# A graph attention network on one core: the second pair's residual sum kept in PSUM, the first and last unit rebuilt

## The chip, the cores and the metric

The kernel runs on one core of a Trainium2 chip. The metric is device microseconds (us) of one execution, the median of several; lower is better. TE below is TensorE (PE in the profile), DVE is VectorE, ACT ScalarE, POOL GpSimd and SP SyncE.

## The reference

Sixteen graphs of 512 nodes with 256 features go through three layers and a last residual normalisation. Everything is fp32.

```python
mask = adjacency_matrix + eye > 0
for l in range(3):
    si = x @ attn_w[l, :d];  sj = x @ attn_w[l, d:]
    scores = si[:, :, None] + sj[:, None, :] + attn_b[l]
    scores = where(scores >= 0, scores, 0.2 * scores)
    attn = softmax(where(mask, scores, -inf))
    h = layernorm(x + attn @ x, g1[l], beta1[l])
    ff = gelu(h @ W1[l] + b1[l]) @ W2[l] + b2[l]
    x = layernorm(h + ff, g2[l], beta2[l])
return layernorm(x_in + x)      # without gain and shift
```

## The kernel before, in words

A **unit** is one layer of one graph: 3 x 16 = 48 units, layer by layer. A graph's 512 nodes are four tiles of 128 rows; tiles 0 and 1 are the first **pair**, 2 and 3 the second. Products run at fp32 accuracy: an operand is split in a high part (fp32r) and a low part (the rest), and three matrix products are summed.

The program is pipelined by hand. Each engine runs the same `slot(old, prev, u, v, w)` for i = -2 to 49, with `w` = unit i+2, `v` = i+1, `u` = i, `prev` = i-1 and `old` = i-2. Within a slot each engine has its own fixed order, written out in its `slot`; semaphores alone tie the engines together. What a slot does:

- **w, scores.** DVE: `dots` (L853, L856: s_i and s_j), `scores` (L867, against s_j spread by TE, L750), `shifts` (L875 top, L878 shift). ACT: `mask` (L577, in layer 0), `exps` (L585 leaky relu, L595 exp, two tiles of each in turn), `split_x` (L602). POOL: `self_loops` (L424), `split_x` (L428, x_lo).
- **v, attention.** TE transposes the probabilities (`turn_prob`, L740), ACT and DVE split them (L608, L885), TE aggregates (L767) into two PSUM banks, `ps_acc[0]` for the first pair and `ps_acc[1]` for the second. DVE: `residual1` (L900, y1 = ps_acc * recip + x_res, into SBUF), `moments` (L909, L913), then `affine1` for each pair: two operations L924 (h = (y1 - mean) * g1) and two L929 (h = h * rstd + beta1). The rstd comes from POOL (`rstd_of`: L434 var, L436 rstd). TE transposes h (`turn_h`, L803), ACT and DVE split it (L615, `h_lo` L936).
- **u, feed-forward.** For k = 0 to 7 TE computes a block of the hidden layer (L726), ACT applies gelu (L632) and rounds it (L639, hid_hi), and the low part is taken by DVE (L945) for k = 0, 1, 3, 4, 6, 7 and by POOL (L488) for k = 2 and 5. Then `feed` (L791), one call for each row tile t, sums over k into the same two banks, ps_acc[t // 2], so a bank is free for u only when v's sum has been read from it.
- **prev, second norm.** DVE `residual2` (L956) and moments; POOL `scale2` (L434 to L444); ACT `normalize2` (L649); POOL `affine2` (L467 times g2, L471 plus beta2). POOL also adds b2 to h (`add_b2`, L461). In layer 2 POOL adds the input (`residual3`, L480), DVE takes moments, POOL `scale3`, ACT `normalize3` (L655), and SP stores (L362).

The order around the change: TE's slot ends with feed t = 0, 1, 2, then `turn_h` for both pairs, then feed t = 3. Before, feed t = 0 waits for the first pair's y1 and t = 2 for the second pair's (`y1_set`). On DVE the slot ends with scores and shifts of w, residual1 and moments of v's second pair, `affine1(v, 0)`, `affine1(v, 1)`, `h_lo`. On POOL it ends with hidden_lo for k = 5, rstd_of(v, 0), affine2(prev, 0), rstd_of(v, 1), affine2(prev, 1) and x_lo of w. Weights are split once for each layer (ACT L568, POOL L417).

## Time and profile before

| | |
|---|---|
| runs | 1710.56, 1708.02, 1710.89 us; median 1710.56 us |
| profiled execution | 1709.94 us; its span 1708.2 us, so 1.7 us lie around the span |
| busy share of the span | TE 91%, DVE 82%, ACT 71%, POOL 69% |
| granted TE clock, mean of the span | 0.983 |

The span runs from the first to the last instruction. A busy share is an average over 48 units, an opening, two changes of layer and an ending, which have different limits; so the views by stretch and the engines' timelines say more than it. In a row of a timeline the first number is the start, the second the length of the one or more (x2) operations; square brackets show how long the engine had been idle and what ended that.

### The profile page before, as it was taken

The page shows a single profiled execution, that of the slowest core. Times are in us where ns is not written, and L with a number is a line of the kernel's source. Part 1 is how long each engine was busy: PE and PEld are TensorE (multiplying, and loading weights), DVE is VectorE, ACT ScalarE, POOL GpSimd, SP SyncE. Part 2 cuts the span into 40 slices and gives each one's busy share as a digit, 9 for nine tenths or more (in the row PEclk, how much of TensorE's full clock was granted, in tenths as well). Part 3 has the DMA queues.
Part 4 walks back from the last instruction along what each step waited for, and adds up shares of the span by engine and source line. Part 5 has one row for each costly group of instructions (what it writes and reads, how often), then busy time and mean ns, then how long its engine had stood idle before and what let it go on. Part 6 is the DMA issues. An engine that isn't in the chain of part 4 may idle for free.

```text
span 1708.2 us, 34859 instructions
## 1 busy us (share of the span) xinstructions
...
## 2 busy tenths in 40 slices
...
DMA packets 72924, 137.13 MB, mean 80 GB/s; under 512 B 7200, under 2 KB 44960, under 8 KB 72736
## 3 DMA queue, kind: packets, MB, share of 16 engines
...
## 4 chain that ended last, share of the span: by engine, by line
DVE 38%; PE 25%; issue 24%; POOL 6%; ACT 4%; DVEq 1%; DMA 1%; POOLq 0%; ACTq 0%; SPq 0%
PE ps_acc L791 9%; PE ps_hid L726 8%; DVE score L867 6%; DVE hid_lo L945 5%; PE ps_turn L740 5%; DVE h L924 5%; DVE h L929 4%; DVE dot_junk L853 4%; DVE dot_junk L856 3%; POOL h_b L461 3%; DVE y L900 3%; ACT hid_hi L639 2%; DVE stats L909 2%; PE ps_turn L803 2%; DVE mv L913 2%
## 5 line engine op out<-in xcount | busy, mean ns | idle before, releaser
L791 PE MATMUL ps_acc<-w_hi,hid_hi 128*128 128x256 f32 x1536 | 444.2, 289 | 17.5 <-DVE hid_lo L945 17.3
L791 PE MATMUL ps_acc<-w_lo,hid_hi 128*128 128x256 f32 x1536 | 435.7, 284 | 0.0
L791 PE MATMUL ps_acc<-w_hi,hid_lo 128*128 128x256 f32 x1536 | 434.4, 283 | 0.0
L632 ACT ACTIVATE hid<-ps_hid,b_col 128x512 f32<-128x512 f32 x384 | 263.5, 686 | 196.5 <-PE ps_hid L726 196.5
L726 PE MATMUL ps_hid<-ht_hi,w_hi 128*128 128x512 f32 x768 | 316.5, 412 | 0.0
L791 PEld LDWEIGHTS ps_acc<-w_hi,hid_hi 128*128 128x128 f32 x1536 | 291.1, 190 | 23.1 <-DVE hid_lo L945 23.0
L726 PE MATMUL ps_hid<-ht_hi,w_lo 128*128 128x512 f32 x768 | 305.8, 398 | 0.0
L726 PE MATMUL ps_hid<-ht_lo,w_hi 128*128 128x512 f32 x768 | 304.7, 397 | 0.0
L791 PEld LDWEIGHTS ps_acc<-w_hi,hid_lo 128*128 128x128 f32 x1536 | 293.4, 191 | 0.0
L791 PEld LDWEIGHTS ps_acc<-w_lo,hid_hi 128*128 128x128 f32 x1536 | 292.7, 191 | 0.0
L434 POOL TENSOR_TENSOR var<-mv,eps_t 128x2 f32<-128x2 f32 x224 | 69.5, 310 | 321.8 <-DVE mv L913 321.7
L945 DVE TENSOR_TENSOR hid_lo<-hid,hid_hi 128x512 fp32r<-128x512 f32 x288 | 226.1, 785 | 69.0 <-ACT hid_hi L639 68.5
L639 ACT ACTIVATE hid_hi<-hid 128x512 fp32r<-128x512 f32 x384 | 233.9, 622 | 0.0
L885 DVE TENSOR_TENSOR pt_lo<-ps_turn,pt_hi 128x512 fp32r<-128x512 f32 x192 | 123.9, 686 | 130.1 <-ACT pt_hi L608 129.5
L767 PE MATMUL ps_acc<-x_hi,pt_hi 128*128 128x256 f32 x768 | 216.0, 281 | 1.5 <-DVE pt_lo L885 1.5
L767 PE MATMUL ps_acc<-x_lo,pt_hi 128*128 128x256 f32 x768 | 215.5, 281 | 0.0
L767 PE MATMUL ps_acc<-x_hi,pt_lo 128*128 128x256 f32 x768 | 215.3, 280 | 0.0
L436 POOL TENSOR_TENSOR rstd<-var,neg_half 128x2 f32<-128x2 f32 x224 | 171.6, 766 | 32.5 <-POOL var L434 0.5
L467 POOL TENSOR_TENSOR x_new<-x_new,g_bc 128x256 f32<-128x256 f32 x192 | 176.2, 938 | 1.7 <-ACT x_new L649 1.7
L488 POOL TENSOR_TENSOR hid_lo<-hid,hid_hi 128x512 fp32r<-128x512 f32 x96 | 138.3, 1440 | 55.8 <-ACT hid_hi L639 54.5
L461 POOL TENSOR_TENSOR h_b<-h,b_bc 128x256 f32<-128x256 f32 x192 | 173.7, 934 | 0.0
L726 PEld LDWEIGHTS ps_hid<-ht_hi,w_lo 128*128 128x128 f32 x768 | 145.0, 189 | 34.7
...
## 6 DMA issues: line engine op xcount, KB each, us to landing
...
```

Source lines behind the costliest of these rows:

```text
L436: tt(rstd[:, s], var[:, s], neg_half[:, s], ALU.pow).then_inc(signal, steps(1, of))
L461: tt(h_b2[:, t, :], h[:, t, :], b2_bc[:, u.layer, :], ALU.add).then_inc(h_b2_set, steps(1, NT))
L467: tt(x_new[:, t, :], x_new[:, t, :], g2_bc[:, u.layer, :], ALU.mult)\
L488: tt(hid_lo[:, k, :], hid[:, k % G_RING, :], hid_hi[:, k, :], ALU.subtract)\
L632: nc.scalar.activation(hid[:, k % G_RING, :], ps_hid[k % F1_BANKS][:, :], ACT.Gelu, bias=b1_col[:, u.layer, k:k + 1]).then_inc(hid_set, st ...
L639: nc.scalar.activation(hid_hi[:, k, :], hid[:, k % G_RING, :], ACT.Copy)\
L726: mm = nc.tensor.matmul(ps_hid[k % F1_BANKS][:, :], w[:, d, cols], ht[:, d, :], start=(n == 0), stop=(n == len(terms) - 1))
L767: mm = nc.tensor.matmul(ps_acc[pair][:, half * D:(half + 1) * D], p[:, jt, cols], xs[:, jt, :], start=(n == 0), stop=(n == len(terms) - 1))
L791: mm = nc.tensor.matmul(ps_acc[pair][:, half * D:(half + 1) * D], g[:, k, cols], w[:, k, :], start=(n == 0), stop=(n == len(terms) - 1))
L867: v_.tensor_tensor_reduce(score[:, t, :], ps_sj[:, :], no_edge[:, t, :], 1.0, LOWEST, ALU.subtract, ALU.max, row_max[:, t:t + 1])\
L885: v_.tensor_tensor(pt_lo[:, jt, :], ps_turn[jt % 2][:, :], pt_hi[:, jt, :], ALU.subtract)\
L945: v_.tensor_tensor(hid_lo[:, k, :], hid[:, k % G_RING, :], hid_hi[:, k, :], ALU.subtract)\
```

## The change

1. The second pair's y1 stays in PSUM: `residual1(v, 1)` writes back into ps_acc[1], the statistics are read from there, `affine1(v, 1)` centres in place in PSUM and writes only its end result, h, to SBUF. `affine1` now runs the second pair first; the first pair is computed as before. So feed t = 2 now waits for two finished tiles of h, `turn_h(0)` for all four and `add_b2` for all four.
2. DVE: residual1 and moments of v's second pair stand before w's last scores and shifts.
3. POOL: rstd_of(v, 0) stands ahead of hidden_lo for k = 5, and rstd_of(v, 1) between the two halves of affine2(prev, 0) (`scale_rows`, `shift_rows`).
4. TE: s_j is spread after hidden block 6 instead of 5; feed takes k in the order 0, 1, 3, 4, 6, 2, 5, 7 (before: 0, 1, 3, 4, 6, 7, 2, 5).
5. ACT: all four leaky relus, then all four exps; in layer 2 `normalize3(old, 1)` moves from after block 6 to after w's leaky relus.
6. Opening: the mask of the first unit by four tiles, a load of the exp table at the start, W1 of the first layer split by DVE (`split_first_weights`) instead of ACT and POOL, and POOL's `weight_lo(1)` moved up.
7. Final unit: second and third norm by DVE (`third_sum`, `third_norm`), beta2 added to the input on POOL ahead of time (`shift_first`), the store in two halves.

```diff
-y1 = sb("y1", [P, NT, D])
+y1 = sb("y1", [P, 2, D])
...
+def y1_row(t):
+    return y1[:, t, :] if t < 2 else ps_acc[1][:, (t - 2) * D:(t - 1) * D]
...
@@ SyncE: store @@
+        if final(u):
+            for pair in range(NP):
+                s = slice(2 * pair, 2 * pair + 2)
+                sp.wait_ge(ready, full - UNIT + steps(2 * pair + 2, NT))
+                sp.dma_start(target[:, s, :], tile[:, s, :]).then_inc(stored, 16)
+            return
@@ GpSimd @@
     def scale3(u, pair):
+        if not u.first_of_layer():
+            pool.wait_ge(normed3, at_last(u) - UNIT + steps(2 * pair + 2, NT))
...
     def add_b2(u):
+        pool.wait_ge(h_set, u.at + UNIT)
         for t in range(NT):
-            pool.wait_ge(h_set, u.at + steps(t + 1, NT))
...
+    def shift_first(u):
+
+        pool.wait_ge(x_first_in, at_last(u) + UNIT)
+        for t in range(NT):
+            tt(x_first(u)[:, t, :], x_first(u)[:, t, :], beta2_bc[:, u.layer, :], ALU.add)\
+                .then_inc(first_shifted, steps(1, NT))
...
         if not u and not w:
-            if old:
+            if prev:
+                shift_first(prev)
+                rstd_of(prev.at, 0, moments2, mv2, var2, rstd2, rstd2_set, 4)
                 scale3(old, 0)
                 scale3(old, 1)
-            if prev:
+                rstd_of(prev.at, 1, moments2, mv2, var2, rstd2, rstd2_set, 4)
                 for pair in range(NP):
-                    scale2(prev, pair)
-                    affine2(prev, pair)
-                for pair in range(NP):
-                    residual3(prev, pair)
+                    rstd_of(at_last(prev), pair, moments3, mv3, var3, rstd3, rstd3_set, 4)
             return
...
-        if v and v.is_first():
-            weight_lo(0)
...
         if old and last(old):
             scale3(old, 1)
+        if v and v.is_first():
+            weight_lo(1)
+        if v:
+            rstd_of(v.at, 0, moments1, mv1, var1, rstd1, rstd1_set, 4)
         if u:
             hidden_lo(u, 1)
-        if v:
-            rstd_of(v.at, 0, moments1, mv1, var1, rstd1, rstd1_set, 4)
         if prev:
-            affine2(prev, 0)
+            scale_rows(prev, 0)
         if v:
             rstd_of(v.at, 1, moments1, mv1, var1, rstd1, rstd1_set, 4)
+        if prev:
+            shift_rows(prev, 0)
...
@@ ScalarE @@
     def mask(u):
+        if u.is_first():
+            for t in range(NT):
+                act.wait_ge(diag_set, steps(t + 1, NT))
+                nc.scalar.activation(no_edge[:, t, :], adj_t[:, t, :], ACT.Relu, bias=BIG, scale=-BIG)\
+                    .then_inc(masked, steps(1, NT))
+            return
...
     act.wait_ge(consts_set, 4)
+    nc.scalar.activation(gelu_probe[:, :], zero_col[:, :], ACT.Exp)
...
-            if u and old and last(old) and k in (2, 6):
-                normalize3(old, k // 4)
+            if u and old and last(old) and k == 2:
+                normalize3(old, 0)
...
             split_x(w)
-            for pair in range(NP):
-                exps(w, pair)
-        if w and w.is_first():
-            weight_hi(0)
+            leaky(w)
+        if u and old and last(old):
+            normalize3(old, 1)
+        if w:
+            exps(w)
@@ TensorE: feed, turn_h, slot @@
-        if half == 0 and next_unit:
-            pe.wait_ge(y1_set, next_unit.at + steps(2 * pair + 2, NT))
+        if t == 0 and next_unit:
+            pe.wait_ge(y1_set, next_unit.at + steps(2, NT))
+        if t == 2 and next_unit:
+            pe.wait_ge(h_set, next_unit.at + steps(2, NT))
...
-        terms = [(g, w, k) for k in VEC_LO + list(POOL_LO)
+        terms = [(g, w, k) for k in VEC_LO[:-1] + list(POOL_LO) + VEC_LO[-1:]
...
     def turn_h(u, pair):
-        pe.wait_ge(h_set, u.at + steps(2 * pair + 2, NT))
+        pe.wait_ge(h_set, u.at + steps(4 - 2 * pair, NT))
...
-            if w and k == 5:
+            if w and k == 6:
                 spread_sj(w)
@@ VectorE @@
     def affine1(u, pair):
...
-        for t in (2 * pair, 2 * pair + 1):
-            v_.scalar_tensor_tensor(out=h[:, t, :], in0=y1[:, t, :], scalar=mv1[:, t, 0:1],
+        for n, t in enumerate((2 * pair, 2 * pair + 1)):
+            centered = y1_row(t) if pair else h[:, t, :]
+            v_.scalar_tensor_tensor(out=centered, in0=y1_row(t), scalar=mv1[:, t, 0:1],
                                     in1=g1_bc[:, u.layer, :], op0=ALU.subtract, op1=ALU.mult)\
                 .then_inc(centered1, steps(1, NT))
-        for t in (2 * pair, 2 * pair + 1):
-            dve.wait_ge(centered1, u.at + steps(t + 1, NT))
-            v_.scalar_tensor_tensor(out=h[:, t, :], in0=h[:, t, :], scalar=rstd1[:, t:t + 1],
+        for n, t in enumerate((2 * pair, 2 * pair + 1)):
+            centered = y1_row(t) if pair else h[:, t, :]
+            dve.wait_ge(centered1, u.at + steps(3 + n if pair == 0 else 1 + n, NT))
+            v_.scalar_tensor_tensor(out=h[:, t, :], in0=centered, scalar=rstd1[:, t:t + 1],
                                     in1=beta1_bc[:, u.layer, :], op0=ALU.mult, op1=ALU.add)\
                 .then_inc(h_set, steps(1, NT))
...
+    def split_first_weights():
+        dve.wait_ge(w_in[0], 16)
+        v_.tensor_copy(w1_hi[:, :, :], staged(0)).then_inc(w_hi_set, 1)
+        dve.wait_ge(w_hi_set, 1)
+        v_.tensor_tensor(w1_lo[:, :, :], staged(0), w1_hi[:, :, :], ALU.subtract).then_inc(w_lo_set, 1)
...
+    def third_sum(u, pair):
+
+        if pair == 0:
+            dve.wait_ge(first_shifted, UNIT)
+        dve.wait_ge(rstd2_set, u.at + steps(2 * pair + 2, 4))
+        for t in (2 * pair, 2 * pair + 1):
+            v_.scalar_tensor_tensor(out=y2[:, t, :], in0=y2[:, t, :], scalar=mv2[:, t, 0:1],
+                                    in1=g2_bc[:, u.layer, :], op0=ALU.subtract, op1=ALU.mult)\
+                .then_inc(centered2, 1)
+        for t in (2 * pair, 2 * pair + 1):
+            dve.wait_ge(centered2, t + 1)
+            v_.scalar_tensor_tensor(out=x_first(u)[:, t, :], in0=y2[:, t, :], scalar=rstd2[:, t:t + 1],
+                                    in1=x_first(u)[:, t, :], op0=ALU.mult, op1=ALU.add)\
+                .then_inc(y3_set, steps(1, NT))
+
+    def third_norm(u, pair):
+        dve.wait_ge(rstd3_set, at_last(u) + steps(2 * pair + 2, 4))
+        for t in (2 * pair, 2 * pair + 1):
+            v_.tensor_scalar(x_first(u)[:, t, :], x_first(u)[:, t, :], mv3[:, t, 0:1], rstd3[:, t:t + 1],
+                             ALU.subtract, ALU.mult).then_inc(normed3, steps(1, NT))
...
+        if prev and final(prev):
+            moments(at_last(old), 1, y3_set, x_first_row(old), stats3, mv3, moments3)
+            residual2(prev, 0)
+            moments(prev.at, 0, y2_set, y2_row, stats2, mv2, moments2)
+            third_sum(prev, 0)
+            residual2(prev, 1)
+            moments(prev.at, 1, y2_set, y2_row, stats2, mv2, moments2)
+            dve.wait_ge(normed3, at_last(prev))
+            moments(at_last(prev), 0, y3_set, x_first_row(prev), stats3, mv3, moments3)
+            third_sum(prev, 1)
+            moments(at_last(prev), 1, y3_set, x_first_row(prev), stats3, mv3, moments3)
+            third_norm(prev, 0)
+            third_norm(prev, 1)
...
-            if w and k >= FT - NT:
+            if w and FT - NT <= k < FT - 1:
                 scores(w, k - (FT - NT))
-        if w:
-            shifts(w)
         if v:
             residual1(v, 1)
-            moments(v.at, 1, y1_set, y1, stats1, mv1, moments1)
+            moments(v.at, 1, y1_set, y1_row, stats1, mv1, moments1)
+        if w:
+            scores(w, NT - 1)
+            shifts(w)
+        if w and w.is_first():
+            split_first_weights()
         if v:
+            affine1(v, 1)
             affine1(v, 0)
-            affine1(v, 1)
```

How this moves instructions on the two engines that matter most. **POOL, end of a slot in layers 0 and 1** (var1 and rstd1 belong to v's first norm, x_new to prev, x_lo to w), before:

```order
L488 TENSOR_TENSOR hid_lo<-hid,hid_hi 128x512
L434 TENSOR_TENSOR var1<-mv1,eps_t 128x2
L436 TENSOR_TENSOR rstd1<-var1,neg_half 128x2
L467 TENSOR_TENSOR x_new<-x_new,g2_bc 128x256 x2
L471 TENSOR_TENSOR x_new<-x_new,beta2_bc 128x256 x2
L434 TENSOR_TENSOR var1<-mv1,eps_t 128x2
L436 TENSOR_TENSOR rstd1<-var1,neg_half 128x2
L467 TENSOR_TENSOR x_new<-x_new,g2_bc 128x256 x2
L471 TENSOR_TENSOR x_new<-x_new,beta2_bc 128x256 x2
L428 TENSOR_TENSOR x_lo<-x_t,x_hi 128x1024
```

and now, the same stretch from the last b2 sum on:

```order
L454 TENSOR_TENSOR var1<-mv1,eps_t 128x2
L456 TENSOR_TENSOR rstd1<-var1,neg_half 128x2
L525 TENSOR_TENSOR hid_lo<-hid,hid_hi 128x512
L494 TENSOR_TENSOR x_new<-x_new,g2_bc 128x256 x2
L454 TENSOR_TENSOR var1<-mv1,eps_t 128x2
L456 TENSOR_TENSOR rstd1<-var1,neg_half 128x2
L501 TENSOR_TENSOR x_new<-x_new,beta2_bc 128x256 x2
L494 TENSOR_TENSOR x_new<-x_new,g2_bc 128x256 x2
L501 TENSOR_TENSOR x_new<-x_new,beta2_bc 128x256 x2
L448 TENSOR_TENSOR x_lo<-x_t,x_hi 128x1024
```

The first rstd has moved ahead of hid_lo (k = 5), and after the second rstd there are now six row operations and not four before x_lo.

**DVE, end of the same slot** (score, top and shift belong to w, y1 and h to v), before:

```order
L945 TENSOR_TENSOR hid_lo<-hid,hid_hi 128x512
L867 ISA score,row_max<-ps_sj,no_edge 128x512
L867 ISA row_max 128x1
L875 SCALAR_TENSOR_TENSOR top<-row_max,s_i 128x4
L878 SCALAR_TENSOR_TENSOR shift<-top 128x4
L900 SCALAR_TENSOR_TENSOR y1<-ps_acc1,recip,x_res 128x256 x2
L909 BN_STATS stats1<-y1 128x6 x2
L913 BN_AGGR mv1<-stats1 128x2 x2
L924 SCALAR_TENSOR_TENSOR h<-y1,mv1,g1_bc 128x256 x2
L929 SCALAR_TENSOR_TENSOR h<-h,rstd1,beta1_bc 128x256 x2
L924 SCALAR_TENSOR_TENSOR h<-y1,mv1,g1_bc 128x256 x2
L929 SCALAR_TENSOR_TENSOR h<-h,rstd1,beta1_bc 128x256 x2
```

and now:

```order
L997 TENSOR_TENSOR hid_lo<-hid,hid_hi 128x512
L949 SCALAR_TENSOR_TENSOR ps_acc1<-ps_acc1,recip,x_res 128x256 x2
L958 BN_STATS stats1<-ps_acc1 128x6 x2
L962 BN_AGGR mv1<-stats1 128x2 x2
L916 ISA score,row_max<-ps_sj,no_edge 128x512
L916 ISA row_max 128x1
L924 SCALAR_TENSOR_TENSOR top<-row_max,s_i 128x4
L927 SCALAR_TENSOR_TENSOR shift<-top 128x4
L975 SCALAR_TENSOR_TENSOR ps_acc1<-ps_acc1,mv1,g1_bc 128x256 x2
L981 SCALAR_TENSOR_TENSOR h<-ps_acc1,rstd1,beta1_bc 128x256 x2
L975 SCALAR_TENSOR_TENSOR h<-y1,mv1,g1_bc 128x256 x2
L981 SCALAR_TENSOR_TENSOR h<-h,rstd1,beta1_bc 128x256 x2
```

The second pair's sum and moments have moved ahead of the last scores, and the two affine blocks have changed places, with PSUM in place of SBUF in the first of them.

**POOL at the very end** (var3 to nmr3 belong to the third norm, adj_t holds the input rows by then), before:

```order
L467 TENSOR_TENSOR x_new<-x_new,g2_bc 128x256 x2
L471 TENSOR_TENSOR x_new<-x_new,beta2_bc 128x256 x2
L480 TENSOR_TENSOR adj_t<-x_new,adj_t 128x256 x4
L434 TENSOR_TENSOR var3<-mv3,eps_t 128x2
L436 TENSOR_TENSOR rstd3<-var3,neg_half 128x2
L442 TENSOR_TENSOR mr3<-mv3,rstd3 128x2
L444 TENSOR_TENSOR nmr3<-mr3,neg_one 128x2
L434 TENSOR_TENSOR var3<-mv3,eps_t 128x2
L436 TENSOR_TENSOR rstd3<-var3,neg_half 128x2
L442 TENSOR_TENSOR mr3<-mv3,rstd3 128x2
L444 TENSOR_TENSOR nmr3<-mr3,neg_one 128x2
```

and now, from shift_first on:

```order
L517 TENSOR_TENSOR adj_t<-adj_t,beta2_bc 128x256 x4
L454 TENSOR_TENSOR var2<-mv2,eps_t 128x2
L456 TENSOR_TENSOR rstd2<-var2,neg_half 128x2
L454 TENSOR_TENSOR var3<-mv3,eps_t 128x2
L456 TENSOR_TENSOR rstd3<-var3,neg_half 128x2
L462 TENSOR_TENSOR mr3<-mv3,rstd3 128x2
L464 TENSOR_TENSOR nmr3<-mr3,neg_one 128x2
...
L454 TENSOR_TENSOR var2<-mv2,eps_t 128x2
L456 TENSOR_TENSOR rstd2<-var2,neg_half 128x2
L454 TENSOR_TENSOR var3<-mv3,eps_t 128x2
L456 TENSOR_TENSOR rstd3<-var3,neg_half 128x2
L454 TENSOR_TENSOR var3<-mv3,eps_t 128x2
L456 TENSOR_TENSOR rstd3<-var3,neg_half 128x2
```

The row operations of the last unit have left POOL; what stays is the beta2 sum, which stands first, and the reciprocal roots. The scale3 of unit 46 (var3 to nmr3, twice) stands between the two rstd2 of unit 47.

## Rows read from the trace of the kernel before

**Rows 1.** Windows: a unit of layer 1, of layer 2; busy PE, PEld, DVE, ACT, POOL, clock.
```profile
925.90:959.00 33.10, 32.00 (x223) 28.99 (x222) 28.33 (x72) 24.00 (x42) 21.40 (x28) 1.00 0.18 64
1302.30:1337.40 35.10, 32.54 (x223) 29.11 (x222) 29.91 (x81) 25.88 (x47) 27.08 (x40) 1.00 0.22 76
```
**Rows 2.** DVE's timeline, the end of a slot in layer 1.
```profile
947.53 0.69 DVE L945 TENSOR_TENSOR hid_lo<-hid,hid_hi 128x512 fp32r<-128x512 f32 x1
...
949.36 0.71 DVE L945 TENSOR_TENSOR hid_lo<-hid,hid_hi 128x512 fp32r<-128x512 f32 x1
...
952.72 0.59 DVE L878 SCALAR_TENSOR_TENSOR shift<-top 128x4 f32<-128x4 f32 x1
953.24 0.86 DVE L900 SCALAR_TENSOR_TENSOR y<-ps_acc,recip,x_res 128x256 f32<-128x256 f32 x2
...
955.06 0.88 DVE L924 SCALAR_TENSOR_TENSOR h<-y,mv,g_bc 128x256 f32<-128x256 f32 x2
...
956.65 1.85 DVE L924 SCALAR_TENSOR_TENSOR h<-y,mv,g_bc 128x256 f32<-128x256 f32 x2
958.42 1.82 DVE L929 SCALAR_TENSOR_TENSOR h<-h,rstd,beta_bc 128x256 f32<-128x256 f32 x2
```
**Rows 3.** POOL's timeline, the same stretch.
```profile
947.96 1.43 POOL L488 TENSOR_TENSOR hid_lo<-hid,hid_hi 128x512 fp32r<-128x512 f32 x1 [1.16 <-ACT hid_hi L639]
...
955.19 0.41 POOL L434 TENSOR_TENSOR var<-mv,eps_t 128x2 f32<-128x2 f32 x1 [1.20 <-DVE mv L913]
...
956.48 1.74 POOL L467 TENSOR_TENSOR x_new<-x_new,g_bc 128x256 f32<-128x256 f32 x2
...
959.92 2.57 POOL L428 TENSOR_TENSOR x_lo<-x_t,x_hi 128x1024 fp32r<-128x1024 f32 x1
```
**Rows 4.** TE's timeline, the end of that slot: start of feed t = 2, transposes of h.
```profile
956.29 0.28 PE L791 MATMUL ps_acc<-w_hi,hid_hi 128*128 128x256 f32 x1
...
959.18 0.60 PE L803 MATMUL ps_turn<-ident,h 128*128 128x128 f32 x4
960.30 0.66 PE L803 MATMUL ps_turn<-ident,h 128*128 128x128 f32 x4 [0.52 <-DVE h L929]
```
**Rows 5.** DVE's and TE's timelines, the end of the slot that prepares unit 2.
```profile
119.40 3.42 DVE L929 SCALAR_TENSOR_TENSOR h<-h,rstd,beta_bc 128x256 f32<-128x256 f32 x2
...
122.88 1.12 PE L803 MATMUL ps_turn<-ident,h 128*128 128x128 f32 x4 [2.99 <-DVE h L929]
```
**Rows 6.** Groups by line and shape, whole span: busy us, mean ns | idle before.
```profile
L900 DVE SCALAR_TENSOR_TENSOR y<-ps_acc,recip,x_res 128x256 f32<-128x256 f32 x192 | 83.7, 476 | 12.3 <-DVE recip L890 9.5 <-PE ps_acc L767 2.6 <-issue 0.3
```
**Rows 7.** ACT's, DVE's and TE's timelines, a slot of layer 2.
```profile
1325.99 1.09 ACT L655 ACTIVATE adj_t<-adj_t,nmr,rstd 128x256 f32<-128x256 f32 x2 [1.27 <-POOL nmr L444]
...
1328.28 1.10 DVE L945 TENSOR_TENSOR hid_lo<-hid,hid_hi 128x512 fp32r<-128x512 f32 x1 [1.22 <-ACT hid_hi L639]
...
1339.20 0.66 PE L803 MATMUL ps_turn<-ident,h 128*128 128x128 f32 x4 [1.00 <-DVE h L929]
```
**Rows 8.** ACT's, TE's, DVE's and POOL's timelines, the opening.
```profile
13.41 1.28 ACT L577 ACT_TABLE_LOAD   x1 [13.41 <-POOL adj_t L424]
14.70 1.91 ACT L577 ACTIVATE no_edge<-adj_t 128x2048 bf16<-128x2048 int32 x1
...
24.62 0.69 PE L740 MATMUL ps_turn<-ident,prob 128*128 128x128 f32 x2 [11.62 <-ACT prob L595]
...
45.08 7.21 DVE L924 SCALAR_TENSOR_TENSOR h<-y,mv,g_bc 128x256 f32<-128x256 f32 x2
...
47.34 4.67 POOL L417 TENSOR_TENSOR w_lo<-w_stage,w_hi 128x2048 fp32r<-128x2048 f32 x1
...
53.54 1.12 PE L803 MATMUL ps_turn<-ident,h 128*128 128x128 f32 x4 [7.20 <-DVE h L929]
```
**Rows 9.** POOL's and ACT's timelines, the ending.
```profile
1682.23 1.43 POOL L480 TENSOR_TENSOR adj_t<-x_new,adj_t 128x256 f32<-128x256 f32 x2
...
1703.69 1.09 ACT L655 ACTIVATE adj_t<-adj_t,nmr,rstd 128x256 f32<-128x256 f32 x2 [0.57 <-POOL nmr L444]
```

More of the change, by code:

```diff
@@ L578, in mask, with leaky @@
                     .then_inc(masked, UNIT)
-            def exps(u, pair):
-                for t in (2 * pair, 2 * pair + 1):
+            def leaky(u):
+                for t in range(NT):
                     act.wait_ge(scored, u.at + steps(t + 1, NT))
@@ L664, in _ @@
             act.wait_ge(consts_set, 4)
+            nc.scalar.activation(gelu_probe[:, :], zero_col[:, :], ACT.Exp)
             def slot(old, prev, u, v, w):
-                if old and last(old) and not u:
+                if old and last(old) and not u and not final(old):
                     normalize3(old, 0)
@@ L899, in residual1, with moments @@
                     t = 2 * pair + half
-                    v_.scalar_tensor_tensor(out=y1[:, t, :], in0=ps_acc[pair][:, half * D:(half + 1) * D],
+                    v_.scalar_tensor_tensor(out=y1_row(t), in0=ps_acc[pair][:, half * D:(half + 1) * D],
                                             scalar=recip[:, t:t + 1], in1=x_res[:, t, :],
                                             op0=ALU.mult, op1=ALU.add).then_inc(y1_set, steps(1, NT))
-            def moments(at, pair, ready, y, stats, mv, signal):
+            def moments(at, pair, ready, row, stats, mv, signal):
                 for half in range(2):
```

61 lines of the change are left out of this document (36 added, 25 removed).

## The prediction

> **What bounds the kernel now.** I read the windows first, because the share over the whole span mixes stages. A unit of layers 0 and 1 lasts 33.1 us with TE busy for 32.0 of it, at full granted clock; a unit of layer 2 lasts 35.1 with 32.5 busy [rows 1]. So TE idles about 1.1 us in each of some 30 units and 2.5 in each of some 13: that is all the body of the program has to give, about 65 us. Next I looked where TE waits, in its timeline: the last wait of a unit is the second `turn_h`, 0.52 us on DVE's L929 [rows 4]. Before that DVE's timeline shows no gap from hid_lo to the last L929, which ends at 958.42 + 1.82 = 960.24 [rows 2]. So the loop is closed by DVE's list at the end of the slot. What is slow in it is not the arithmetic. L924 twice takes 0.88 at 955.06, when POOL computes two tiny roots, and 1.85 at 956.65, when POOL runs row operations (L467 and then L471) [rows 2, 3]; L924 twice takes 7.21 when POOL splits x and then W (w_lo alone 4.67) [rows 8]. An operation of DVE that reads two tensors from SBUF and one of POOL take turns. An operation with one input from PSUM does not: L900 averages 476 ns over all 192, whatever POOL does [rows 6], 0.43 apart within a pair [rows 2].
>
> **The change, part by part.** The sum is made against the profiled execution (1709.94 us: span 1708.2 and 1.7 around it); the median of the runs shown is 0.6 above it.
>
> *Units of layers 0 and 1.* I walk one unit with the old times [rows 2 to 4].
> - POOL. rstd_of(v, 0) now stands ahead of hid_lo for k = 5. Its var cannot start until the moments of the first pair are there (about 947.6) and takes turns with DVE's L945 of 947.53, so until 948.2; var and rstd together take 1.3 less what overlaps (955.19 to 956.48). L488 therefore runs from about 949.1 instead of 947.96, to 950.5. At 949.36 DVE wants its own hid_lo (k = 6), two SBUF inputs: it waits and ends at about 951.0 instead of 950.07. That is +0.92 which the diff does not show.
> - DVE from there: one score 0.61, hid_lo (k = 7) 0.61, then residual1 and moments of the second pair, 1.82 (953.24 to 955.06). They end at about 954.0, 1.1 earlier than before, since a score, top and shift now come behind. These (1.2 to 1.9 us; shift alone took 0.59 beside POOL) fill the 1.3 us in which POOL makes the second rstd.
> - The second pair's four affine operations read PSUM. No row has DVE writing PSUM. Nearest below: 0.40 each, as L900 and the undisturbed L924. Nearest above: 0.91, L929 beside POOL (1.82 for two). I take 0.40, because the one row with a PSUM operand and POOL beside it shows no surcharge. Both tiles of h are then ready at about 956.95.
> - TE. Feed t = 2 was under way from 956.29; now it waits for those two tiles, so some 0.7 to 1.3 us, and ends near 956.95 + 2.89 = 959.8 (2.89 is 956.29 to 959.18). That wait is covered as long as the first pair's h comes later, and it does:
> - The first pair's four operations have two SBUF inputs and now meet POOL's last row operations. They take turns at about 0.88 each, the first one a little less: the last h at about 960.2, as before (960.24). The gain of the PSUM block is eaten by the collision at k = 6 and by six row operations after the second rstd instead of four.
> - `turn_h(0)` used to run before that (959.18) and now waits for all four tiles, so both groups follow the last h: one group's 0.60 less its overlap, some 0.4, per unit. Period **+0.39 us**, 30 units: **+11.7**. At the two layer switches the same costs about 0.5 each: **+1.0**.
> - s_j after block 6, the new feed order, the leaky relus first: TE and ACT have their results before DVE asks, so nothing. The cover is DVE's own list; if that were shorter, they would count.
>
> *Layer 2.* normalize3 sits in ACT's queue ahead of the gelu of block 7 and the rounding of block 6: it waited 1.27 for POOL and ran 1.09, and DVE stood 1.22 before hid_lo for k = 6 [rows 7]. Behind the leaky relus it delays nobody who closes the loop; the exps behind it are needed only at the next slot. DVE gains the 1.22, and the 1.1 of the list above, and loses in the first pair again: last h 1.17 earlier, less 0.44 for the second transpose: **-0.73 us** in 13 units: **-9.5**. Bounds: 0 if POOL's chain for the third norm decides instead, -1.6 if the whole idle time before `turn_h` (1.00) and more goes.
>
> *Opening.* The table load of 1.28 waited for the first adjacency sum, and the mask of 1.91 came as one piece before any score [rows 8]. With the load done early and a quarter of the mask enough to start, TE's first transposes come some 3.3 earlier than 24.62 (1.28 + three quarters of 1.91 = 2.7, and the rest from exps that no longer alternate with leaky relus); w_hi off ACT's queue gives 0.5 more. DVE's 7.21 loses w_lo, 4.67, which moves up into idle time of POOL; x_lo's share stays, on the first pair now. Sum for the second `turn_h` (53.54): **-8.4**. DVE pays a copy and a subtraction of 128x2048 for W1, while it waits for TE: POOL's 4.67 for such a subtraction bounds each of the two from above, and TE's first transposes and ACT's splitting of them have to come before DVE is wanted again; half of it beyond that cover would be +2. Bounds for the opening: -3 (only the mask) to -11. Unit 2 had one slip of x_lo in front of DVE's last operation: 3.42 instead of 1.82, and TE waited 2.99 instead of 0.52 [rows 5]. If the new order spares it: **-2.5**.
>
> *Ending.* POOL's chain is L480 until 1683.7, later two more rounds of L467, L471, L480 and the roots, until ACT's last normalisation ends at 1704.78 [rows 9]. Now, from 1683.7 - 0.7 (unit 47 comes that much earlier): four beta2 sums at 0.7, 2.8; the first rstd 1.2; scale3 of unit 46 twice, 3.3; the second rstd 1.2, to 1691.5; third_sum 1.8; moments 1.1; roots 1.4; third_norm 1.6: 1697.4. **-7.4**. Bounds: 0 and -10.
>
> The Trainium skill speaks against the body of this change: "VectorE: DVE Perf Modes", section on the TRN2 errata, gives VectorE a fixed 58 cycles from SBUF and 120 from PSUM at 0.96 GHz, so by an estimate from that page each of the four operations would cost 0.065 us more and the period 0.26, and the sum would be 1702 to 1703. The trace does not agree for reads: 476 ns with PSUM [rows 6] against 0.88 / 2 without it [rows 2]; for writes no run here shows it yet.
>
> Sum: -8.4 - 2.5 + 11.7 + 1.0 - 9.5 - 7.4 = -15.1, so 1709.94 - 15.1 = **1695 us**.
>
> **Rivals.**
> - *A, slower: x_lo overtakes.* After the second rstd (end r) POOL has six row operations, then x_lo, 2.57. DVE's first operation of the first pair asks at about r + 1.73 (a small rest and four times 0.40), while POOL's fourth begins at r + 2.06. If the four PSUM operations lose 0.33 together (0.08 each, writing PSUM or a wait between the two that depend on each other), DVE falls one turn behind, and its last operation stands behind x_lo, as in unit 2: 2.99 - 0.52 = 2.47 a unit [rows 5]. For it: the margin is thin, and DVE writing PSUM is unseen. Against: L900. 30 units: +74, 1769 us.
> - *B, no collision at k = 6.* If POOL's L488 gets out of the way (the roots sooner, or hid_hi of k = 6 later), the 0.92 goes from every unit: -28, 1667 us. Against: the moments of the first pair, on which POOL waits, leave no room before 949.36.
> - *C, the parts at the ends and in layer 2 do not pay.* normalize3 delays the exps, or the last store and POOL's chain decide: without the -9.5 and with half the -7.4, 1708 us; that is the case in which the change does not do what it says.
>
> **How the numbers follow.** Forecast 0.58, A 0.18, B 0.12, C 0.12. A measurement of this kernel tells about 0.2% (3.4 us) from no change. The forecast and B are faster; C lies across the bound, 0.04 faster and 0.08 the same; A is slower. So faster 0.74, same 0.08, slower 0.18. The forecast's own range is 1684 to 1706, from the bounds of layer 2, the opening and the ending; with B and C the range is 1660 to 1716 and leaves out A.
>
> **What would show it.** Right: L488 (k = 5) about 1.1 later and DVE's hid_lo for k = 6 at about 1.6 instead of 0.71; the PSUM operations about 0.40 each beside POOL; feed t = 2 with a wait of about 1 on h; both groups of `turn_h` back to back after the last h; periods of 33.5 in layer 1 and 34.3 in layer 2; the second `turn_h` of the opening near 46. Wrong: an L929 of the first pair with some 2.5 behind x_lo (A); hid_lo for k = 6 at 0.7 and a period under 33 (B); a PSUM operation at 0.5 or more.

## The result, and the profile after

The changed kernel takes **1686.47 us** (median of 4 runs, 1685.7 to 1687.28) against 1710.28 in the same series: a ratio of 0.9864, 95% interval 0.9852 to 0.9877. Its profiled execution spans 1684.9 us, 23.3 less than before. The forecast was 1695, with 1684 to 1706 as its own range.

The order of the work in a slot of layer 1 came out as it was walked. DVE's timeline, one slot (start, length, line):

```profile
943.00 0.69 DVE L997 TENSOR_TENSOR hid_lo<-hid,hid_hi 128x512 fp32r<-128x512 f32 x1
...
944.83 1.57 DVE L997 TENSOR_TENSOR hid_lo<-hid,hid_hi 128x512 fp32r<-128x512 f32 x1
...
947.54 0.87 DVE L949 SCALAR_TENSOR_TENSOR ps_acc<-ps_acc,recip,x_res 128x256 f32<-128x256 f32 x2
...
950.67 0.88 DVE L975 SCALAR_TENSOR_TENSOR ps_acc<-ps_acc,mv,g_bc 128x256 f32<-128x256 f32 x2 [0.18 <-POOL rstd L456]
951.47 0.87 DVE L981 SCALAR_TENSOR_TENSOR h<-ps_acc,rstd,beta_bc 128x256 f32<-128x256 f32 x2
952.25 1.50 DVE L975 SCALAR_TENSOR_TENSOR h<-y,mv,g_bc 128x256 f32<-128x256 f32 x2
953.68 1.84 DVE L981 SCALAR_TENSOR_TENSOR h<-h,rstd,beta_bc 128x256 f32<-128x256 f32 x2
```

POOL in the same slot:

```profile
944.56 1.30 POOL L525 TENSOR_TENSOR hid_lo<-hid,hid_hi 128x512 fp32r<-128x512 f32 x1
...
949.84 0.69 POOL L456 TENSOR_TENSOR rstd<-var,neg_half 128x2 f32<-128x2 f32 x1
950.49 1.42 POOL L501 TENSOR_TENSOR x_new<-x_new,beta_bc 128x256 f32<-128x256 f32 x2
951.86 1.61 POOL L494 TENSOR_TENSOR x_new<-x_new,g_bc 128x256 f32<-128x256 f32 x2
953.44 1.80 POOL L501 TENSOR_TENSOR x_new<-x_new,beta_bc 128x256 f32<-128x256 f32 x2
955.20 2.56 POOL L448 TENSOR_TENSOR x_lo<-x_t,x_hi 128x1024 fp32r<-128x1024 f32 x1
```

And TE: the transposes of h of the unit before (that row counts seven of the eight), the first product of feed t = 2, the eight transposes, and the first product of feed t = 3:

```profile
922.24 0.98 PE L850 MATMUL ps_turn<-ident,h 128*128 128x128 f32 x7
...
952.39 0.38 PE L838 MATMUL ps_acc<-w_hi,hid_hi 128*128 128x256 f32 x1 [1.22 <-DVE h L981]
...
955.57 1.09 PE L850 MATMUL ps_turn<-ident,h 128*128 128x128 f32 x8
956.42 0.36 PE L838 MATMUL ps_acc<-w_hi,hid_hi 128*128 128x256 f32 x1
```

The kernel before, first product of feed t = 3 behind the transposes of [rows 4]:

```profile
960.71 0.37 PE L791 MATMUL ps_acc<-w_hi,hid_hi 128*128 128x256 f32 x1
```

How to read them together, against [rows 2 to 4]: POOL's L525 begins 1.56 us after DVE's hid_lo for k = 4 instead of 0.43, and so lies over DVE's hid_lo for k = 6, which takes 1.57 instead of 0.71. The four operations with PSUM start 0.40 apart while POOL runs L501, then L494, beside them; the first pair's four, with two SBUF inputs, take 3.27 together while POOL runs L494 and L501. TE waits 1.22 for h; that wait is only just covered, as the last product of that feed ends at 955.53 and the last h at 955.52 (953.68 + 1.84). Feed t = 3 starts 0.90 after the last h, and started 0.47 after it before (960.71 against 960.24). From 922.24 to 955.57 is a period of 33.33 (before: 33.08).

Groups by line and shape over the whole span (busy us, mean ns | idle before):

```profile
L997 DVE TENSOR_TENSOR hid_lo<-hid,hid_hi 128x512 fp32r<-128x512 f32 x288 | 263.3, 915 | 48.4 <-ACT hid_hi L682 48.1 <-issue 0.3
L975 DVE SCALAR_TENSOR_TENSOR ps_acc<-ps_acc,mv,g_bc 128x256 f32<-128x256 f32 x96 | 42.4, 488 | 10.2 <-POOL rstd L456 10.2
L949 DVE SCALAR_TENSOR_TENSOR y<-ps_acc,recip,x_res 128x256 f32<-128x256 f32 x96 | 42.1, 480 | 11.6 <-DVE recip L939 9.8 <-PE ps_acc L812 1.8
L949 DVE SCALAR_TENSOR_TENSOR ps_acc<-ps_acc,recip,x_res 128x256 f32<-128x256 f32 x96 | 41.9, 478 | 0.0
L981 DVE SCALAR_TENSOR_TENSOR h<-ps_acc,rstd,beta_bc 128x256 f32<-128x256 f32 x96 | 41.6, 475 | 0.0
```

L949 takes as long when it writes PSUM as when it writes SBUF, 478 and 480 ns, and two in a row take 0.87, as two L924 undisturbed with SBUF alone take 0.88 [rows 2].

The span cut at the start of the last transpose of h of a unit, in us (unit 0 first; layer switches are the two periods in which units 16 and 17, or 32 and 33, come in; the 0.7 of unit 47 that the prediction booked with the ending stands with its unit):

| stretch | before | after | difference | prediction |
|---|---|---|---|---|
| start to unit 0 | 54.23 | 44.92 | -9.3 | -8.4 |
| units 1 to 3 | 103.34 | 99.74 | -3.6 | -2.5 + 1.2 |
| units 4 to 15 | 397.53 | 402.12 | +4.6 | +4.7 |
| first switch | 73.84 | 73.45 | -0.4 | +0.5 |
| units 18 to 31 | 464.07 | 469.19 | +5.1 | +5.5 |
| second switch | 72.84 | 73.34 | +0.5 | +0.5 |
| units 34 to 47 | 488.97 | 476.38 | -12.6 | -9.5 - 0.7 |
| ending | 53.34 | 45.73 | -7.6 | -6.7 |

The median period went from 33.08 to 33.35 in layers 0 and 1 and from 35.09 to 34.16 in layer 2.

### The profile page after: what moved, and what is told of

It reads as the page before. It is cut to its first block, busy times and chain, and to the rows that moved or that the text cites. A ratio compares the mean times of both kernels' runs of the same rounds, so it can differ in the third digit from the quotient of the medians.

```text
span 1684.9 us, 34698 instructions
## 1 busy us (share of the span) xinstructions
PE 1557.9 (92%) x10560; PEld 1411.2 (84%) x10560; DVE 1383.2 (82%) x3550; ACT 1210.2 (72%) x2095; POOL 1148.5 (68%) x1553
## 4 chain that ended last, share of the span: by engine, by line
DVE 36%; PE 30%; issue 24%; POOL 4%; ACT 3%; DMA 1%; DVEq 1%; POOLq 0%; ACTq 0%; SPq 0%
PE ps_hid L771 10%; PE ps_acc L838 10%; DVE hid_lo L997 6%; PE ps_turn L785 5%; DVE dot_junk L900 5%; DVE h L981 4%; DVE dot_junk L903 3%; DVE score L916 3%; PE ps_turn L850 3%; DVE stats L958 3%; DVE mv L962 2%; POOL rstd L456 2%; ACT hid_hi L682 2%; DVE h L975 2%; DVE ps_acc L975 2%
## 5 line engine op out<-in xcount | busy, mean ns | idle before, releaser
L838 PE MATMUL ps_acc<-w_hi,hid_hi 128*128 128x256 f32 x1536 | 449.2, 292 | 66.4 <-DVE h L981 56.9
L997 DVE TENSOR_TENSOR hid_lo<-hid,hid_hi 128x512 fp32r<-128x512 f32 x288 | 263.3, 915 | 48.4 <-ACT hid_hi L682 48.1
L626 ACT ACTIVATE score<-score,s_i 128x512 f32<-128x512 f32 x192 | 128.9, 713 | 85.6 <-DVE row_max L916 85.5
L494 POOL TENSOR_TENSOR x_new<-x_new,g_bc 128x256 f32<-128x256 f32 x188 | 190.0, 1032 | 0.0
L456 POOL TENSOR_TENSOR rstd<-var,neg_half 128x2 f32<-128x2 f32 x224 | 158.9, 709 | 32.1
```

The costliest lines, as they stand in the source:

```text
L456: tt(rstd[:, s], var[:, s], neg_half[:, s], ALU.pow).then_inc(signal, steps(1, of))
L494: tt(x_new[:, t, :], x_new[:, t, :], g2_bc[:, u.layer, :], ALU.mult)\
L626: nc.scalar.activation(score[:, t, :], score[:, t, :], ACT.Prelu, bias=s_i[:, t:t + 1], alpha=SLOPE).then_inc(leaked, steps(1, NT))
L838: mm = nc.tensor.matmul(ps_acc[pair][:, half * D:(half + 1) * D], g[:, k, cols], w[:, k, :], start=(n == 0), stop=(n == len(terms) - 1))
L997: v_.tensor_tensor(hid_lo[:, k, :], hid[:, k % G_RING, :], hid_hi[:, k, :], ALU.subtract)\
```

## The experiments

Each is the changed kernel with one edit, compared with the kernel before; differences here are to the changed kernel's 1686.47 (0.9864).

**1. POOL's hid_lo ahead of the first root.**

```diff
+                if n == 1:
+                    pool.wait_ge(hid_lo_vec, u.at + steps(k + 1, FT))
...
+                if u:
+                    hidden_lo(u, 1)
                 if v:
                     rstd_of(v.at, 0, moments1, mv1, var1, rstd1, rstd1_set, 4)
-                if u:
-                    hidden_lo(u, 1)
```

> The changed kernel, with POOL's hid_lo for k = 5 put back ahead of rstd_of(v, 0) and made to wait until DVE's hid_lo for k = 4 is done, so that it runs beside DVE's scores, which read PSUM. Collision theory (0.9 us of every unit is lost where POOL's hid_lo meets DVE's hid_lo for k = 6): that operation falls from 1.57 us to 0.7 to 1.0, the period of layer 1 from 33.35 to 32.5 to 32.8, of layer 2 from 34.16 to 33.4 to 33.7, total 1649 to 1660. Rival (the loop has another limit right behind, TE's 32 us of products or POOL's own list): hid_lo is as short, but the period stays at 33.2 or more, total 1680 to 1690. Second rival: the root of the first pair, now later, delays POOL's row operations so that x_lo is met: period over 34.

Measured: 1653.41 us, ratio 0.9668 (0.9654 to 0.9683), 33.1 less. Periods 32.64 and 33.31. POOL's and DVE's timelines in one slot of layer 1:

```profile
926.14 1.30 POOL L527 TENSOR_TENSOR hid_lo<-hid,hid_hi 128x512 fp32r<-128x512 f32 x1 [1.56 <-DVE hid_lo L999]
...
927.14 0.85 DVE L999 TENSOR_TENSOR hid_lo<-hid,hid_hi 128x512 fp32r<-128x512 f32 x1
```

POOL waits 1.56 us, and the kernel gains 0.7 in a unit of layers 0 and 1 and 0.85 in one of layer 2: hid_lo for k = 6 falls from 1.57 to 0.85 (0.71 in the kernel before). Both rivals fall. This is rival B of the prediction, made true: the 0.92 a unit that it was to give in layers 0 and 1 came to 0.7.

**2. The same without the added wait** (the second half of that edit alone).

> As the first experiment (POOL's hid_lo for k = 5 ahead of the first root), but without the added wait on DVE's hid_lo for k = 4. Theory (what counts is which work of DVE POOL's hid_lo lies beside; ACT now rounds block 5 early enough for POOL to start before DVE's hid_lo for k = 4): the collision moves to k = 4, that operation goes from 0.69 to 1.3 to 1.6 us, hid_lo for k = 6 is short, period of layer 1 33.1 to 33.4, total 1673 to 1687. Rival (the place ahead of the root is enough): period 32.6, total 1651 to 1656.

Measured: 1678.8 us, 0.9824 (0.9807 to 0.984). DVE's timeline in layer 1:

```profile
947.63 1.39 DVE L997 TENSOR_TENSOR hid_lo<-hid,hid_hi 128x512 fp32r<-128x512 f32 x1
...
950.17 1.02 DVE L997 TENSOR_TENSOR hid_lo<-hid,hid_hi 128x512 fp32r<-128x512 f32 x1
```

The first is k = 4, the second k = 6: the collision moved. The period of layers 0 and 1 is 33.5, slightly more than the 33.1 to 33.4 expected, since both pay now. In layer 2 neither pays (medians 0.69 and 0.71), so there the new place alone is enough; the period fell to 33.19, and that carried the total into the expected range. The place ahead of the root is not what counts in itself, the work of DVE that POOL lies beside is.

**3. y1 of the second pair in SBUF.**

```diff
-        y1 = sb("y1", [P, 2, D])
+        y1 = sb("y1", [P, NT, D])
...
-            return y1[:, t, :] if t < 2 else ps_acc[1][:, (t - 2) * D:(t - 1) * D]
+            return y1[:, t, :]
...
-                    centered = y1_row(t) if pair else h[:, t, :]
+                    centered = h[:, t, :]
```

> The changed kernel, with the second pair's y1 and its centred value in SBUF again; orders and waits as in the change. Theory (operations with two inputs in SBUF take turns with POOL's, those with PSUM don't): the four operations of the second pair go from 0.40 to about 0.88 each, all eight then need more turns than POOL has row operations, and the last ones stand behind x_lo: last h 2.5 to 3.5 us later, period of layer 1 about 36 to 37, total 1790 to 1850. Rival (the gain is the order of the work, the place of y1 does nothing): the four operations stay at 0.40 to 0.5, period within 0.3 of 33.35, total 1684 to 1700.

Measured: 1848.29 us, 1.0808 (1.0792 to 1.0824), 162 more; periods 37.5 and 37.2. DVE's and TE's timelines in layer 1:

```profile
1049.74 1.70 DVE L975 SCALAR_TENSOR_TENSOR h<-y,mv,g_bc 128x256 f32<-128x256 f32 x2 [0.18 <-POOL rstd L456]
1051.36 1.81 DVE L981 SCALAR_TENSOR_TENSOR h<-h,rstd,beta_bc 128x256 f32<-128x256 f32 x2
1053.09 1.82 DVE L975 SCALAR_TENSOR_TENSOR h<-y,mv,g_bc 128x256 f32<-128x256 f32 x2
1054.83 2.99 DVE L981 SCALAR_TENSOR_TENSOR h<-h,rstd,beta_bc 128x256 f32<-128x256 f32 x2
...
1053.22 0.58 PE L838 MATMUL ps_acc<-w_hi,hid_hi 128*128 128x256 f32 x1 [2.98 <-DVE h L981]
```

All eight operations take turns with POOL and the last stand beside x_lo. The new order of the slot without PSUM is far slower than the old one with SBUF: this order needs the PSUM operations. PSUM with the old order was not run. The period grew by 4.1, half a microsecond past the expected 36 to 37: TE waits 2.98 before feed t = 2, and that feed then lasts from 1053.22 to the transposes at 1058.51, past the last h (1054.83 + 2.99 = 1057.82), at a granted clock of 0.50, the lower of its two levels (1.2 and 2.4 GHz), as TE's row and a window over that feed show (busy times of TE, its loads, DVE, ACT and POOL, then the clock):

```profile
1058.51 1.41 PE L850 MATMUL ps_turn<-ident,h 128*128 128x128 f32 x8
```
```profile
1053.20:1058.50 5.30, 5.28 (x24) 5.28 (x25) 4.62 (x4) 0.87 (x4) 3.94 (x3) 0.50 0.56 187
```

**4. One more DVE operation, 0.4 us, between the two affine blocks.** The copied tile is read by nobody.

```diff
                     affine1(v, 1)
+                    if v.has_before():
+                        dve.wait_ge(spare_set, v.at)
+                    v_.tensor_copy(spare[:, :], ps_turn[1][:, 0:D]).then_inc(spare_set, UNIT)
                     affine1(v, 0)
```

> The changed kernel with one more operation on DVE between the two affine blocks: a copy of 128x256 from PSUM into a tile that nobody reads, about 0.4 us. Theory of the thin margin (rival A of the prediction: 0.33 us, then DVE falls a turn behind and its last operation waits for x_lo): the second L981 row of the first pair reaches about 3.4 for two instead of 1.84, period of layer 1 up by 2.2 to 2.9, total 1780 to 1815. Rival (no cliff, each delay costs itself): period up by 0.4, total 1700 to 1708.

Measured: 1796.24 us, 1.0501 (1.0485 to 1.0516), 110 more for 48 times 0.4. DVE's and TE's timelines, then a window of that kernel, behind the transposes of a unit (TE, TE load, DVE, ACT, POOL busy, granted clock):

```profile
998.11 3.44 DVE L983 SCALAR_TENSOR_TENSOR h<-h,rstd,beta_bc 128x256 f32<-128x256 f32 x2
...
1001.60 1.09 PE L852 MATMUL ps_turn<-ident,h 128*128 128x128 f32 x8 [2.35 <-DVE h L983]
```
```profile
964.40:971.50 7.10, 7.03 (x44) 6.90 (x45) 1.59 (x4) 3.59 (x6) 0.00 (x0) 0.76 0.58 207
```

The cliff of rival A stands where it was put. The period of layers 0 and 1 rose by 3.6, though, not by 2.2 to 2.9. The slip explains 2.3, by TE's wait of 2.35; the rest lies behind it: after that idle time the clock granted to TE is 0.76 on average over 7.1 us, a mixture of its two levels (1.2 and 2.4 GHz). From 965.76 to 968.96 the products of feed t = 3 start 0.21 apart, where 0.12 is the distance at full clock: 1.4 over 15 steps, which is about the 1.3 that the slip leaves. In layer 2 the period rose by 0.7 only; no slip there.

**5. The second pair's transposes first.**

```diff
-                    turn_h(v, 0)
                     turn_h(v, 1)
+                    turn_h(v, 0)
```

(ACT's and DVE's splits and the waits follow in the same order.)

> The changed kernel, with the second pair's transposes of h ahead of the first pair's on TE, and ACT's and DVE's splits in the same order: the second pair is complete some 3 us before the first. Theory (the 0.4 us by which a period grew in layers 0 and 1 is the second transpose group behind the last h): the first group runs under the wait, period 33.35 to about 33.0 to 33.1, layer 2 34.16 to 33.8 to 33.9, total 1669 to 1676. Rival (what closes the loop is DVE's and ACT's split of both groups, or TE finishes feed t = 2 too late for it): period within 0.1 of 33.35, total 1683 to 1689.

Measured: 1674.1 us, 0.9786 (0.977 to 0.9803), 12.4 less; periods 33.07 and 33.90. The swap is worth 0.28 a unit. DVE's and TE's timelines in layer 1:

```profile
913.44 1.84 DVE L981 SCALAR_TENSOR_TENSOR h<-h,rstd,beta_bc 128x256 f32<-128x256 f32 x2
...
915.12 1.04 PE L850 MATMUL ps_turn<-ident,h 128*128 128x128 f32 x8
```

TE goes from feed t = 2 into the transposes without a wait, 0.16 before the last h (915.28), and feed t = 3 starts 0.63 after it (915.91) instead of 0.90. So the range was met, but not quite as the theory had it: there is no wait left under which a group could run, because feed t = 2 ends just as the last h does. That keeps the swap from giving back all of the 0.43 by which feed t = 3 had moved away from the last h.

**6. Both, 1 and 5.**

> The changed kernel with both edits together: POOL's hid_lo for k = 5 ahead of the first root, behind DVE's hid_lo for k = 4, and the second pair's transposes of h first. Theory (the two losses are separate: 33.0 us and 12.4 us as measured one by one): period of layer 1 about 32.35, of layer 2 33.05, total 1639 to 1643. Rival (TE, with 32.0 us of products a unit, is now the bound and takes up part): period 32.5 or more, total 1646 to 1653.

Measured: **1639.16 us**, 0.9586 (0.9572 to 0.96); periods 32.34 and 33.03. The two add up (33.1 + 12.4 = 45.5; measured 47.3). It beats both kernels. Window of one unit of layer 1:

```profile
900.00:932.34 32.34, 31.78 (x223) 29.04 (x222) 27.53 (x73) 24.14 (x44) 20.67 (x28) 1.00 0.20 65
```

TE is busy for 31.78 of 32.34 us: in these units little is left to take.

**7. The opening undone.**

```diff
+                if v and v.is_first():
+                    weight_lo(0)
                 if prev:
                     scale2(prev, 0)
...
-                if w and w.is_first():
-                    split_first_weights()
```

(and the mask in one piece, no early exp table, `weight_hi(0)` behind the first exps, `weight_lo(1)` behind x_lo)

> The changed kernel with the opening of before: mask of the first unit in one piece, no early load of the exp table, W1 of the first layer split by ACT and POOL, both first weight_lo where they stood. Theory (the opening alone gives what the prediction put at 8.4 us, and unit 2's slip was spared by the new order of the slot, not by the opening): the second transposes of h come at 53 to 55 us, units 1 to 4 keep their periods of 33.0 to 33.4, total 1694 to 1698. Rival (the opening also decides how units 1 to 3 fall into step): 12 to 13 us in all, total 1698 to 1700. Second rival (the opening is hidden behind DMA): total 1686 to 1689.

Measured: 1694.37 us, 0.9912 (0.9897 to 0.9926), 7.9 more. The total lies in the theory's range by luck, since both of the theory's claims fell. The transposes of unit 0 come at 51.26, not at 53 to 55: of the 9.3 that the change gained there, the opening's own edits give 6.3 and the new slot 3.0. And unit 2's slip is back, with the new order of the slot in place (its period is 35.65, where the changed kernel has 33.34). DVE and POOL:

```profile
115.22 3.45 DVE L978 SCALAR_TENSOR_TENSOR h<-h,rstd,beta_bc 128x256 f32<-128x256 f32 x2
...
115.86 2.54 POOL L448 TENSOR_TENSOR x_lo<-x_t,x_hi 128x1024 fp32r<-128x1024 f32 x1
```

**8. The ending undone**: POOL's and ACT's second and third norm for the last unit and the single store of the kernel before.

```diff
-                        shift_first(prev)
...
+                        for pair in range(NP):
+                            scale2(prev, pair)
+                            affine2(prev, pair)
+                        for pair in range(NP):
+                            residual3(prev, pair)
```

> The changed kernel with the ending of before: second and third norm of the last unit by POOL and ACT, one store. Theory (POOL's chain of row operations sets the end; the prediction put the gain at 7.4 with 0.7 of it from unit 47): from the last transposes of h to the end of the span 52 to 53.5 us instead of 45.8, total 1692 to 1695. Rival (the store's landing and TE's last feed set the end): within 2 us of the changed kernel, 1685 to 1689.

Measured: 1695.47 us, 0.9914 (0.9897 to 0.9931), 9.0 more, half a microsecond past the expected range; the ending takes 53.1 instead of 45.7, and that is 7.4 of it. Most of the rest is one period of layer 1, unit 21 with 34.91 instead of 33.41, whose cause stays open.

**9. normalize3 back after block 6.**

```diff
-                    if u and old and last(old) and k == 2:
-                        normalize3(old, 0)
+                    if u and old and last(old) and k in (2, 6):
+                        normalize3(old, k // 4)
...
-                if u and old and last(old):
-                    normalize3(old, 1)
```

> The changed kernel with normalize3(old, 1) back after block 6 in ACT's queue. Theory (there it delays gelu and rounding, and DVE waits; the prediction put layer 2's gain down to this): DVE stands 1 us or more before hid_lo for k = 6, the period of layer 2 goes from 34.16 to 35.1 to 35.6, total 1698 to 1706; layers 0 and 1 unchanged. Rival (layer 2 gains by the order of DVE and POOL, and DVE's collision for k = 6 covers the delay): period of layer 2 up by less than 0.4, total 1686 to 1692.

Measured: 1697.71 us, 0.993 (0.9915 to 0.9945), 11.2 more; layer 2's period 34.84, so +0.68 where 0.9 to 1.4 was expected, and the total just below its range. Of the 12.5 by which the profiled spans differ, the 14 units of layer 2 give 9.8 and the same unit 21 of layer 1 gives 1.5. DVE's timeline in layer 2 of this kernel, then of the changed one, hid_lo for k = 6 in both:

```profile
1361.73 1.09 DVE L995 TENSOR_TENSOR hid_lo<-hid,hid_hi 128x512 fp32r<-128x512 f32 x1 [1.22 <-ACT hid_hi L682]
```
```profile
1355.49 1.71 DVE L997 TENSOR_TENSOR hid_lo<-hid,hid_hi 128x512 fp32r<-128x512 f32 x1
```

With normalize3 in the way DVE waits 1.22 and then runs 1.09; without it DVE does not wait, but meets POOL's hid_lo and takes 1.71. The collision gave back 0.6 of the 1.2. So each of the two had half hidden the other.

**10. s_j after block 5 and the old order of k.**

```diff
-VEC_LO[:-1] + list(POOL_LO) + VEC_LO[-1:]
+VEC_LO + list(POOL_LO)
...
-                    if w and k == 6:
+                    if w and k == 5:
```

> The changed kernel with s_j spread after block 5 again and feed in the old order of k (0, 1, 3, 4, 6, 7, 2, 5). Theory (the prediction costed both edits at nothing, because DVE's own list covers them): periods within 0.1 of 33.35 and 34.16, total 1683 to 1690. Rival (the early s_j holds TE by 0.55 us and the rounding of blocks 6 and 7 with it, so DVE waits): period up by 0.2 to 0.6, total 1694 to 1712. Second rival (ACT rounds block 5 later and so POOL's hid_lo comes later still): in between.

Measured: 1688.12 us, 0.9882 (0.9867 to 0.9897), an interval that overlaps the changed kernel's; periods 33.34 and 34.18. Costed at nothing, they cost nothing that can be told here.

## Why the prediction was right, and where it was off

The mechanism held in layers 0 and 1: the collision at k = 6 (predicted end 951.0 for a start of 949.36, that is 1.64; measured 1.57), the PSUM operations at 0.40, TE's covered wait (0.7 to 1.3; measured 1.22), the last h nearly where it was, 0.43 for the transposes behind it (0.4 forecast). (The prediction's 0.43 from start to start is half of a pair's 0.86; L900's starts lie 0.40 apart, median of its pairs, as the walk has it.) Experiment 3 shows that PSUM is what makes the order bearable, experiment 4 that the margin before rival A is real and under 0.4 us. It was even crossed once in the changed kernel. DVE's, POOL's and TE's timelines at unit 20:

```profile
718.39 3.45 DVE L981 SCALAR_TENSOR_TENSOR h<-h,rstd,beta_bc 128x256 f32<-128x256 f32 x2
...
719.02 2.54 POOL L448 TENSOR_TENSOR x_lo<-x_t,x_hi 128x1024 fp32r<-128x1024 f32 x1
...
721.90 1.09 PE L850 MATMUL ps_turn<-ident,h 128*128 128x128 f32 x8 [1.88 <-DVE h L981]
```

That period is 35.64 instead of 33.35: rival A at 2.3 us (2.47 forecast), in one unit of 48; why in this one stays open.

The total was 8 us too high. Layer 2 gives 2.4 of it, units 1 to 3 give 2.3, and the opening, the first switch and the ending some 0.9 each. By these steps:

- *"the last h at about 960.2, as before"*. Counted from the transposes of the unit before, the last h came 0.17 earlier than before (median of layers 0 and 1), where the walk had 0.04. The transposes cost the 0.43 that they were given, so the period rose by 0.27, not 0.39. In the table the units 4 to 31 come near the forecast by luck: two periods of the changed kernel are longer than the rest, by 1.3 (unit 11, cause open) and by 2.3 (unit 20).
- *Layer 2, -0.73 in 13 units.* Measured -0.93 as the median, and -12.6 over the 14 units 34 to 47, of which 1.5 is one period of 36.57 in the kernel before. The last h came 1.36 earlier, where 1.17 was walked; the transposes cost 0.43, where 0.44 was. The part of the step that says why is half right: normalize3's place is worth 0.68 (experiment 9), because the collision takes over where it left; the remaining 0.25 is the slot's own order, which gains there and loses 0.27 in layers 0 and 1.
- *Unit 2: "If the new order spares it: -2.5"*. The slip did go, but not through the new order alone: with the old opening it is there again (experiment 7). So with this order the opening decides it; by what, no run shows, and the new opening with the old order was not run. Units 1 and 3 were longer than the median before (33.49 and 34.00) and are not now, so the 1.2 that the sum added for units 1 to 3 did not come either.
- *Opening, -8.4.* The size is near (-9.3), its parts are not: 6.3 come from the opening's own edits and 3.0 from the slot, to which the prediction gave some 0.6 (the leaky relus first). TE's first transposes came 3.5 earlier, with 3.3 forecast; 1.3 of that is the slot's, as with the old opening they start at 23.31 instead of 24.62 [rows 8]. The other 1.7 is the step *"x_lo's share stays, on the first pair now"*: of DVE's 7.21 [rows 8], 5.52 are left with the old opening, where w_lo lies beside it, and 1.48 in the changed kernel. TE and DVE with the old opening (experiment 7), then TE, POOL and DVE of the changed kernel:

```profile
23.31 1.97 PE L782 MATMUL ps_turn<-ident,prob 128*128 128x128 f32 x8 [10.41 <-ACT prob L634]
...
42.95 5.52 DVE L972 SCALAR_TENSOR_TENSOR h<-y,mv,g_bc 128x256 f32<-128x256 f32 x2
```
```profile
21.12 1.97 PE L785 MATMUL ps_turn<-ident,prob 128*128 128x128 f32 x8 [8.15 <-ACT prob L638]
...
38.89 2.36 POOL L448 TENSOR_TENSOR x_lo<-x_t,x_hi 128x1024 fp32r<-128x1024 f32 x1
...
39.08 0.88 DVE L975 SCALAR_TENSOR_TENSOR ps_acc<-ps_acc,mv,g_bc 128x256 f32<-128x256 f32 x2 [0.27 <-POOL rstd L456]
39.87 0.87 DVE L981 SCALAR_TENSOR_TENSOR h<-ps_acc,rstd,beta_bc 128x256 f32<-128x256 f32 x2
40.65 1.48 DVE L975 SCALAR_TENSOR_TENSOR h<-y,mv,g_bc 128x256 f32<-128x256 f32 x2
```

The second pair runs beside x_lo, from PSUM, and loses nothing by it (0.88 and 0.87 for two); the first pair meets the end of x_lo alone, 1.48 instead of 0.88.

- *W1 on DVE.* The bound of 4.67 for each was wide: the cast took 1.22 and the subtraction 2.29, in a stretch in which DVE then still waited 1.51 for ACT.

```profile
17.97 1.22 DVE L1014 CAST w_hi<-w_stage 128x2048 fp32r<-128x2048 f32 x1
19.22 2.29 DVE L1016 TENSOR_TENSOR w_lo<-w_stage,w_hi 128x2048 fp32r<-128x2048 f32 x1
23.03 0.69 DVE L934 TENSOR_TENSOR pt_lo<-ps_turn,pt_hi 128x512 fp32r<-128x512 f32 x1 [1.51 <-ACT pt_hi L651]
```

The Trainium skill, "VectorE: DVE Perf Modes", section on the perf-mode tier table, gives 1227 and 2293 ns for these two, fp32 in SBUF with 2048 elements; the trace agrees, 1.22 and 2.29.

- *Ending, -7.4 with 0.7 of it from unit 47.* Measured -7.6 behind unit 47's transposes, and 7.4 by experiment 8, so 0.7 to 0.9 more than the 6.7 that is left. The walk itself was near: from the end of unit 46's sum with the input (L480, now L510) to the end of the last normalisation 14.4 us were walked and 14.8 measured (1667.56 to 1682.31), where it had been 21.1. POOL's beta2 sums took 2.84 as walked, and DVE had one wait that the walk did not have, 1.63 for ACT's last normalisation of unit 46. What the walk put at nothing is the store: behind the last normalisation the span lasts 2.6 us instead of 3.4, now that the first half of the rows has gone ahead, and 3.4 again with the single store of experiment 8. POOL's and DVE's timelines of the changed kernel:

```profile
1667.49 2.84 POOL L517 TENSOR_TENSOR adj_t<-adj_t,beta_bc 128x256 f32<-128x256 f32 x4
...
1676.35 0.75 DVE L958 BATCH_NORM_STATS2 stats<-adj_t 128x6 f32<-128x256 f32 x2 [1.63 <-ACT adj_t L698]
...
1681.57 0.74 DVE L1036 TENSOR_SCALAR adj_t<-adj_t,mv,rstd 128x256 f32<-128x256 f32 x2 [0.67 <-POOL rstd L456]
```

Rival B's chance was set low because the moments of the first pair leave POOL no room before hid_lo for k = 6. That reading was right for the change as it stands, and experiment 1 shows what it missed as a rival: it takes no room ahead of the moments, only POOL's two jobs in the other order and a wait.
